# Tile 0 ahead of tile 1 between attention and the expert projections

**Profile.** The page is one execution under the profiler, slowest core; times in us unless marked ns, Lnnn a source line. Parts: engine busy times, 40 slices in busy tenths (PEclk is TensorE's granted clock), DMA queues, the critical chain, the costliest instruction groups (busy, mean ns, idle before and its releaser), DMA issues.

```text
span 79.9 us, 1898 instructions; the slowest of 8 cores (78.6 to 79.9 us)
## 1 busy us (share of the span) xinstructions
PE 71.1 (89%) x561; PEld 63.8 (80%) x561; DVE 51.7 (65%) x134; ACT 46.6 (58%) x92; POOL 40.9 (51%) x34
## 2 busy tenths in 40 slices
PE   2995899794799999999999999999999999999900
PEld 1382494681599999999999999999999999999800
DVE  0008489636728798569966175579888879597170
ACT  0739299246692886856220665577898855585220
POOL 5000291775746398888600098757789660515000
PEclk9999999999965999999999999999999999999999
DMA  0774999999999200006768796640000000000002
GB/s 0 216 147 131 335 157 268 289 289 286 338 339 330 115 8 0 0 0 197 186 183 228 164 281 188 189 168 0 0 8 0 4 4 0 0 0 0 8 0 66
DMA packets 4474, 10.24 MB, mean 128 GB/s; under 512 B 496, under 2 KB 1520, under 8 KB 4464
## 3 DMA queue, kind: packets, MB, share of 16 engines
q1 hardware_dynamic: 4320, 10.05, 43.6%
q10 hardware_dynamic: 144, 0.07, 0.3%
HBM read 9.98 MB, written 0.13 MB: 127 GB/s over the span
## 4 chain that ended last, share of the span: by engine, by line
PE 82%; DVE 8%; issue 5%; ACT 1%; DVEq 0%; ACTq 0%
PE psum L800 17%; PE psum L801 17%; PE psum L804 17%; PE psum L843 12%; PE psum L689 3%; PE psum L716 3%; PE psum L851 2%; PE psum L752 1%; DVE bns L485 1%; PE psum L696 1%; DVE qx L535 1%; PE psum L897 1%; PE psum L748 1%; DVE yo L497 1%; DVE rden L558 1%
## 5 line engine op out<-in xcount | busy, mean ns | idle before, releaser
L315 POOL TENSOR_TENSOR wl<-raw,wh 128x512 fp32r<-128x512 f32 (+1 forms) x23 | 35.1, 1528 | 17.4 <-ACT wh L343 16.7
L800 PE MATMUL psum<-x1th,wh 128*128 128x256 f32 x92 | 28.3, 308 | 0.0
L801 PE MATMUL psum<-x1th,wl 128*128 128x256 f32 x92 | 26.6, 289 | 0.0
L804 PE MATMUL psum<-x1tl,wh 128*128 128x256 f32 x92 | 26.6, 289 | 0.0
L800 PEld LDWEIGHTS psum<-x1th,wh 128*128 128x128 f32 x92 | 18.1, 197 | 0.2
L801 PEld LDWEIGHTS psum<-x1th,wl 128*128 128x128 f32 x92 | 18.1, 197 | 0.2
L804 PEld LDWEIGHTS psum<-x1tl,wh 128*128 128x128 f32 x92 | 18.1, 197 | 0.0
L343 ACT ACTIVATE wh<-raw 128x512 fp32r<-128x512 f32 (+1 forms) x22 | 15.8, 723 | 0.0
L424 ACT ACTIVATE qx<-psum 128x512 f32<-128x512 f32 x12 | 7.2, 598 | 8.9 <-PE psum L804 8.9
L424 ACT ACTIVATE gates<-psum 128x512 f32<-128x512 f32 x11 | 6.6, 599 | 7.6 <-PE psum L804 7.2
L843 PE MATMUL psum<-att,raw 128*128 128x256 f32 x44 | 11.0, 378 | 0.0
(11 more groups left out here) (128 smaller groups left out, 99.6 us busy)
## 6 DMA issues: line engine op xcount, KB each, us to landing
raw<-w_units SPq DMA_DIRECT2D x23, 384.0 KB, 6.5
in_pre<-pre_in SPq DMA_DIRECT2D x1, 208.5 KB, 3.9
in_a<-a_in SPq DMA_DIRECT2D x1, 192.0 KB, 2.4
in_b<-b_in SPq DMA_DIRECT2D x1, 130.5 KB, 2.3
in_xpre<-x_pre_in SPq DMA_DIRECT2D x1, 128.0 KB, 3.9
in_const<-const_in SPq DMA_DIRECT2D x1, 128.0 KB, 3.8
in_router<-router_in SPq DMA_DIRECT2D x1, 128.0 KB, 4.7
out<-yo SPq DMA_DIRECT2D x1, 64.0 KB, 1.6
```

What stands on the lines that cost most here:

```text
L315: G.tensor_tensor(wl[:, u % W_SLOTS, 0:width(u)], raw[:, u % RAW_SLOTS, 0:width(u)], wh[:, u % W_SLOTS, 0:width(u)].bitcast(f32), ALU.subt ...
L800: mm(dst, big, hi, start=start, stop=False, skip_group_check=True)
L801: mm(dst, small, hi, start=False, stop=False, skip_group_check=True)
L804: return mm(dst, big, lo, start=False, stop=stop, skip_group_check=True)
```

**Old kernel.**

| | before |
|---|---|
| time, median of 3 runs | 81.66 us (81.53 to 81.94) |
| profiled execution: time, span of its slowest core | 81.47 us, 79.9 us |
| spans of the 8 cores | 78.6 to 79.9 us |
| granted TensorE clock, core 0 and core 5 (the profiled one) | 0.997, 0.979 |
| TensorE busy | 71.1 us (89%) |
| VectorE, ScalarE, GpSimd busy | 51.7, 46.6, 40.9 us |
| granted clock of the profiled core, 22 to 26 us and 26 to 34 us | 0.57, 1.00 |

**Reference program.**

```python
x = _layernorm(x + attention(x, W_qkv, W_out))        # chunked linear attention, 16 heads of 8
logits = x @ gate_w.T                                 # 64 experts, 8 groups; 4 groups, then 8 experts kept
scores = sigmoid(logits)                              # choice on scores + bias, weights from scores
rw = scatter(2.5 * topk_w / (topk_w.sum() + 1e-20))   # (tokens, 64)
expert_out = (silu(x @ Wg[e].T) * (x @ Wu[e].T)) @ Wd[e].T      # for all 64 experts, inner width 88
out = sum_e(expert_out[e] * rw[:, e]) + shared_mlp(x)           # two shared experts
x = _layernorm(x + out)
```

**Modification.** The first output projection is issued after a quarter of tile 1's attention products. On VectorE tile 0 is normalised before tile 1 is divided. On TensorE the gate and up products of units 0 and 1 and the up product of unit 2 are done on tile 0's 128 columns, with tile 1's transposes and the logits between them, and then on tile 1's; from `gate(2)` on all is 256 columns wide again. PSUM banks are assigned anew, the warming matmuls of this stretch are gone, and ScalarE, routing and the first down projections are reordered.

```diff
-        yb = [bank[0][:, 0:P], bank[2][:, 0:P]]
-        x1tb = [bank[3][:, 0:P], bank[4][:, 0:P]]
-        x1tb_act = [bank[5][:, 0:P], bank[6][:, 0:P]]
-        lgb = [bank[7][:, 0:NE], bank[2][:, 0:NE]]
+        yb = [bank[4][:, 0:P], bank[7][:, 0:P]]
+        x1tb = [bank[2][:, 0:P]] * TILES
+        x1tb_act = [bank[6][:, 0:P]] * TILES
+        lgb = [bank[7][:, 0:NE], bank[6][:, 0:NE]]
...
             deviation(0, 0)
-            S.activation(identr[:, :], ident, ACT.Copy).then_inc(s_idr, 1)
-            deviation(0, 1)
             split(4)
             tokens_upper(0)
+            deviation(0, 1)
+            table(2, ACT.Silu)
+            tokens_upper(1)
             split(5)
-            tokens_upper(1)
-            table(2, ACT.Silu)
             scores(0)
             scores(1)
...
             divide(0)
-            divide(1)
             dve.wait_ge(s_y, 1)
             stats(0, 0, yb[0])
             moments(0, 0)
+            deviation(0, 0)
+            normalise(0, 0, yb[0], x1s[:, 0, :], s_x1)
+            divide(1)
             dve.wait_ge(s_y, 2)
             stats(0, 1, yb[1])
             moments(0, 1)
-            deviation(0, 0)
-            normalise(0, 0, yb[0], x1s[:, 0, :], s_x1)
+            tokens(0)
+            tokens_lower(0)
             deviation(0, 1)
             normalise(0, 1, yb[1], x1s[:, 1, :], s_x1)
-            tokens(0)
-            tokens_lower(0)
             tokens(1)
             tokens_lower(1)
...
-            attended(1)
-            pe.wait_ge(s_rdtc, 1)
+            pe.wait_ge(s_att, (QUADS - 1) * TILES)
+            residual(0)
+            residual(1)
+            attended_state(1)
+            attended_own(1, (0, 1))
             output(0)
+            attended_own(1, (1, HQ))
             output(1)
-            keep_warm(2, bank[3])
...
             tokens(0)
-            keep_warm(1, bank[1])
-            tokens(1)
-            logits(0)
-            logits(1)
...
+            def tile_upper(dst, u, col, t):
+                pe.wait_ge(s_wl, u + 1)
+                own = slice(P * t, P * t + P)
+                for c in range(CPU):
+                    part = dst[:, OWN * c + P * t:OWN * c + P * t + P]
+                    big, small = (w[:, u % W_SLOTS, P * (col + c):P * (col + c) + P] for w in (wh, wl))
+                    mm(part, big, x1th[:, own], start=(t == 0 and c == 0), stop=False, skip_group_check=True)
+                    mm(part, small, x1th[:, own], start=False, stop=False, skip_group_check=True)
+            def tile_lower(dst, u, col, t):
+                for c in range(CPU):
+                    last = mm(dst[:, OWN * c + P * t:OWN * c + P * t + P],
+                              wh[:, u % W_SLOTS, P * (col + c):P * (col + c) + P], x1tl[:, P * t:P * t + P],
+                              start=False, stop=True, skip_group_check=True)
+                return last
+            def tile_product(dst, u, col, t):
+                tile_upper(dst, u, col, t)
+                return tile_lower(dst, u, col, t)
...
+            pe.wait_ge(s_x1h, 1)
+            tile_upper(gbk[0], 0, 0, 0)
+            tile_upper(ubk[0], 0, CPU, 0)
+            pe.wait_ge(s_x1l, 1)
+            tile_lower(gbk[0], 0, 0, 0)
+            tile_lower(ubk[0], 0, CPU, 0)
+            tile_product(gbk[1], 1, 0, 0)
+            tokens(1)
+            tile_product(ubk[1], 1, CPU, 0)
+            logits(0)
+            tile_product(ubk[2], 2, CPU, 0)
+            logits(1)
             pe.wait_ge(s_x1h, TILES)
-            for u in range(7):
-                gate_up(u)
+            pe.wait_ge(s_x1l, TILES)
+            for u in range(G_BANKS):
+                tile_product(gbk[u], u, 0, 1).then_inc(s_g, 1)
+                tile_product(ubk[u], u, CPU, 1).then_inc(s_u, 1)
+            tile_product(ubk[2], 2, CPU, 1).then_inc(s_u, 1)
+            gate(2)
+            for u in range(3, 8):
+                gate(u)
+                if u == 3:
+                    pe.wait_ge(s_sig, TILES)
+                up(u)
```

More of the change, by code:

```diff
@@ L394, in _ @@
             split(1)
+            S.activation(identr[:, :], ident, ACT.Copy).then_inc(s_idr, 1)
             act.wait_ge(s_rdt, 1)
@@ L440, in _ @@
             silu(6)
-            weights()
             split(12)
             silu(7)
+            weights()
             split(13)
@@ L604, in _ @@
             V.memset(wt[:, :, NE:NE + 1], 1e-20).then_inc(s_gtake, 1)
+            product(0)
             dve.wait_ge(s_best, TILES * GROUPS)
@@ L617, in _ @@
             step(last)
+            product(1)
             after(4)
@@ L623, in _ @@
             step(V.tensor_scalar(choice[:, :, :], masked, 0.0, None, ALU.add))
-            product(0)
             after(6)
@@ L628, in _ @@
             step(last)
+            product(2)
             after(7)
@@ L632, in _ @@
             step(last)
-            product(1)
+            product(3)
             after(8)
@@ L637, in _ @@
             step(V.tensor_reduce(wsum[:, 0, :], wt, AX.X, ALU.add))
-            product(2)
+            product(4)
             after(10)
@@ L644, in _ @@
                                 wsum[:, 1, t:t + 1], RSCALE, ALU.mult, ALU.mult).then_inc(s_rw, 1)
-            product(3)
-            product(4)
+            product(5)
             dve.wait_ge(s_rt, 1)
@@ L651, in _ @@
             weigh(2)
-            product(5)
+            product(6)
             weigh(3)
-            product(6)
+            product(7)
             weigh(4)
-            product(7)
             weigh(5)
+            product(8)
             weigh(6)
-            product(8)
             weigh(7)
@@ L741, in _, with attended_state @@
             scores(1)
-            def attended(t):
+            def attended_state(t):
                 pe.wait_ge(s_att, (QUADS - 1) * (t + 1))
@@ L749, in attended, with attended_own @@
                        skip_group_check=True)
-                for h in range(HQ):
+            def attended_own(t, heads):
+                for h in range(*heads):
                     for g in range(QUADS):
@@ L753, in attended @@
                                   att[:, t, g, P * h:P * h + P], start=False, stop=True, skip_group_check=True)
-                last.then_inc(s_numt, 1)
+                if heads[1] == HQ:
+                    last.then_inc(s_numt, 1)
             pe.wait_ge(s_prod, 1)
@@ L761, in _ @@
             pe.wait_ge(s_sm, 1)
-            attended(0)
+            attended_state(0)
+            attended_own(0, (0, HQ))
             pe.wait_ge(s_rden, 1)
@@ L768, in _, with residual @@
             last.then_inc(s_rdt, 1)
+            def residual(t):
+                mm(yb[t], x_own[t], ident, start=True, stop=False, skip_group_check=True)
             def output(t):
-                mm(yb[t], x_own[t], ident, start=True, stop=False, skip_group_check=True)
                 pe.wait_ge(s_ao, t + 1)
@@ L788, in logits @@
                 pe.wait_ge(s_x1ts, t + 1)
+                if t:
+                    pe.wait_ge(s_x1h, TILES)
                 mm(lgb[t], x1ts[:, P * t:P * t + P], gw, start=True, stop=True).then_inc(s_lg, 1)
             tokens(0)
-            keep_warm(1, bank[1])
-            tokens(1)
-            logits(0)
-            logits(1)
             def split_product(dst, u, col, hi, lo, start, stop):
@@ L801, in split_product, with gate @@
                 mm(dst, small, hi, start=False, stop=False, skip_group_check=True)
-                if u == 0:
-                    pe.wait_ge(s_x1l, TILES)
                 return mm(dst, big, lo, start=False, stop=stop, skip_group_check=True)
-            def gate_up(u):
+            def gate(u):
                 pe.wait_ge(s_wl, u + 1)
@@ L813, in gate_up, with up @@
                 last.then_inc(s_g, 1)
-                if u < U_BANKS:
-                    pe.wait_ge(s_x1l, TILES)
-                else:
+            def up(u):
+                if u >= U_BANKS:
                     before = u - U_BANKS
@@ L826, in gate_up @@
                 last.then_inc(s_u, 1)
+            def gate_up(u):
+                gate(u)
[17 more added lines that the diff above has]
+                return tile_lower(dst, u, col, t)
             def down(u):
@@ L853, in whole_down @@
                        start=(u == WHOLE[0] and c == 0), stop=False, skip_group_check=True)
-            pe.wait_ge(s_x1h, TILES)
-            for u in range(7):
-                gate_up(u)
+            pe.wait_ge(s_x1h, 1)
[10 more added lines that the diff above has]
+            logits(1)
+            pe.wait_ge(s_x1h, TILES)
+            pe.wait_ge(s_x1l, TILES)
[5 more added lines that the diff above has]
+            for u in range(3, 8):
+                gate(u)
+                if u == 3:
+                    pe.wait_ge(s_sig, TILES)
+                up(u)
             for t in range(TILES):
@@ L866, in _ @@
             native_down(0)
-            gate_up(7)
+            gate_up(8)
             native_down(1)
-            gate_up(8)
+            gate_up(9)
```

(5 more changed lines are left out.)

**Effect.** Run time went up by 11.9%.

| | before | after |
|---|---|---|
| time, median | 81.61 us (81.53 to 81.94) | 91.0 us (90.58 to 91.86) |
| ratio to before, 95% interval | | 1.1194 (1.109 to 1.1298) |
| profiled execution: time, span of its slowest core | 81.47, 79.9 us | 90.58, 89.0 us |
| cores whose clock stayed full: span | 78.6 to 78.8 us | 81.0 to 82.0 us |
| cores with a longer half-clock stretch: span | 79.8 and 79.9 us | 87.5 to 89.0 us |

Which cores lose the clock changes from one execution to the next, so that the two dies often differ; all six executions of the changed kernel took 90.6 to 92.1 us.

A forecast was written before the change was run, and what follows sets the result against it. From 22.00 us TensorE was taken as the bound, its start waiting on a serial chain. From 20.85, 60 x 0.09 + 0.75 ends at 27.0 against 25.6, 1.4 us later: 82.9 us predicted, range 80.9 to 85.0.

The forecast's parts named there:

- estimate of 1.4 us more for the split products: First gate and up products on TensorE: 60 of 128 columns end at 27.0, where 30 of 256 ended at 25.6.
- half-clock cost: Matmuls from 22.2 to 25.8 ran at 0.21 against 0.12; cores without that end 1.3 us sooner; cost expected to stay.
- price of a 128-column product: Each split product on TensorE taken as 0.09 us; at 0.07 about 0.7 us later, at 0.13 over 3.
- the forecast's own sum: First gate product at 20.85, then 60 x 0.09 + 0.75 for transposes and logits, ending at 27.0.
- serial chain: Division, statistics, normalisation, transposes, splits, logits before TensorE's projections: tile 0's statistics 0.8 us earlier, tile 1's division 1.6 later.
- Routing: Routing moves under half a microsecond and should hide behind TensorE.
- The sentence on a faster outcome: Clock stays full or its low stretch falls into waits, giving back 1.2 us; 128 columns cost 0.06; about 80.6 us; faster 0.22.

**Why the prediction was wrong.**

Forecast were 82.9 us, 80.9 to 85.0, by an estimate of 1.4 us more for the split products. The time is 91.0.

**The step that failed: that the half-clock cost would stay as it was.** The prediction saw that TensorE's pause would grow a little and that some cores ran at half clock behind it, and it carried the cost over unchanged, 1.3 us by the spans of 79.9 and 78.6. It became 8.0 us (89.0 against 81.0). Before, 256-column products followed the fall, and the clock was back at 25.9 us, within 4 us of their start. After, sixty 128-column products follow it, and it stays at half through all of them, on core 6 from 21.0 to 37.9 us. This is the main cause, shown from three sides. With the pauses filled by nine idle matmuls the changed kernel took 82.96 us and all eight cores ended at 81.0 to 81.4 us: without the fall 8.0 us are gone. With the split alone, in the old order, it was 91.53 us. With as many matmuls 256 columns wide it was 85.49 us. The kernel before had paid 1.3 us for its own fall, so of the 9.1 us by which the slowest core's span grew (79.9 to 89.0) 6.7 are the clock and 2.4 the change at full clock.

**The price of a 128-column product was set too low.** The estimate took 0.09 us, between 0.07 and 0.13 from one- and 64-column matmuls that also load 128x128 weights. It is 0.112 us, against 0.118 for 256 columns. The 0.07 was a misreading of the row of four one-column matmuls: it took 0.28 us for the length of one of them, and they last 0.17 to 0.25. The kernel before had the price in the same stretch of core 0, in four 128-column matmuls (first row) and in the weight loads of the four one-column ones (second row):

```profile
9.67 0.61 PE L730 MATMUL psum<-pv,pk 128*128 128x128 f32 x4
10.01 0.53 PEld L732 LDWEIGHTS psum<-in_pre,pk 128*128 128x128 f32 x4
```

One of these matmuls lasts 0.275 us and one of these loads 0.192, so either kind follows its like at 0.11 us, before one column as before 128. On cores that kept the clock the span grew by 2.4 us (81.0 against 78.6) where 1.4 were forecast; the first wide product started at 28.3 us, not at 27.0, which is where the forecast's own sum ends with 0.112 in it. That alone would have put the forecast at 84.2 us, inside its range; the clock took the time out of it.

**The serial chain was read nearly rightly.** Tile 0's statistics came 0.5 us earlier than before, where 0.8 were forecast, but the first gate product was put at 20.85 us and came at 20.94, behind a normalisation of tile 0 that ended at 19.18 (19.05 forecast); tile 1's division came 1.7 us later (1.6 forecast). Routing stayed hidden: on a core that kept the clock TensorE waited 0.6 us for tile 0's columns, up to 20.94, and for nothing behind that.

**The clock was named, on the wrong side.** The sentence on a faster outcome had the clock staying full and giving back 1.2 us. The clock did decide, but by a fall that now costs over six times that. The order alone, with wide products, took 84.29 us: a late start of the first products, and half clock on all eight cores, for 6.8 us on the slowest. So neither the order nor the split gained by itself, and both together with the clock kept still took 82.96 us, 1.4 more than before.

The Trainium skill, "TensorE: Matmul & The Clock Gate", section "What's actually happening", says that a hardware monitor sets the clock by how busy TensorE has been. The fall behind the pauses agrees (with the order alone TensorE worked 0.86 us of the four from 18 to 22, then ran at half clock). For the return, the busy row is no guide here: in the changed kernel, on core 6, it read 4.00 us of 4.00 in the windows from 22 to 34 us at a clock of 0.50.

What stays open: what exactly the clock follows. The runs show split products of 128 columns at half clock for 12 to 14 us without a return, and 256-column ones with a return. The 128 columns as such are not the reason: in the run with sixty wide products one core fell to half clock at 15.8 us and was back at 19.2 among attention's matmuls, which are 128 columns wide or less. The narrow and the wide run also differ in the flags that begin a sum in PSUM, which no run separates, and split products of other widths or weight types were not run.

**What to carry to other kernels.**

Before a wide stream of matmuls is cut into narrow ones to start sooner, read at what distance its weight loads can follow each other: here that was 0.11 us, and half the columns took 95% of the time. Look at the granted clock of each core and at what follows a fall; a fall of the clock cost 1.3 us ahead of 256-column products and 8.0 us ahead of the 128-column ones. Where a pause cannot be closed, try idle matmuls in it: here nine of them were worth 8.0 us.

**What the runs showed of the hardware that was not expected.**

- TensorE can show busy time without a gap and stay at half clock. In the split alone it did so from 22.9 to 39.9 us, 12.2 us of it in split products.
- The same split products ran at full clock from start to end where the pauses ahead of them were filled, on all eight cores, and on the cores of the changed kernel that kept it (0.112 us each, 81.0 us of span): they did not bring it down, they only failed to bring it back. A fall behind a pause can come some way into them: in the split alone, on core 5, at 24.4 us, 1.8 us after the first.
- In the wide stream the return came 1.9 to 5.3 us after its start on the cores shown or named above, latest with the order alone.
